# A gated recurrence and a quantized convolution block on eight cores: no wide GpSimd instruction, and the convolution as three scaled evictions by ScalarE

## Chip, cores and metric

One Trainium2 chip, all 8 NeuronCores. Each core runs the same program on its own batch row (4096 tokens of 1024 numbers); the cores don't talk to each other. The metric is device microseconds (us) of the slowest core. TensorE is PE in the rows, VectorE DVE, ScalarE ACT, GpSimd POOL, SyncE (which issues the DMAs) SP.

## The reference, cut to what matters

```python
# attention part: x is (8, 4096, 1024)
xn = layernorm(x)
u = xn @ W_in.T                              # 256 states
a, b, c, d = split(silu(xn @ W_sel_in.T) @ W_sel_out.T, 4)
h_t = sigmoid(a_t) * h_{t-1} + tanh(b_t) * u_t          # scan over the tokens
y = (tanh(c) * h + d_param * sigmoid(d) * u) @ W_out.T
x = x + layernorm(y)
# feed-forward part
h = act_quant(layernorm(x)) @ weight_quant(w1).T         # 4096 hidden rows
h = silu(depthwise_conv1d(h, conv_w, conv_b))            # over tokens, taps t-1, t, t+1
x = x + layernorm(act_quant(h) @ weight_quant(w2).T)
# act_quant: per token, round(x * 127 / max|x|); weight_quant: clip(round(w / mean|w|), -1, 1)
```

## The kernel before

Every engine has a queue that is written out in program order by `q.op`; an instruction waits on semaphores for the results it needs, and an engine takes its instructions strictly in that order.

**The attention part** goes over 32 groups of 128 tokens, in steps H. A step works on several groups at once: statistics and centring of group H (`ln1_stats`, `ln1_chain`, `ln1_center`), transposes of group H-1, and the end of group H-6 (`out_mm`, `out_stats`, `out_chain`, `out_res`). Two groups make a block of 256 tokens: in an odd step the block's projections (`usel_mm`) and, for an older block, the recurrence on VectorE (`recur`: the gates' scaling L351, the products L353 and L355, the scan L359, L362, L364); in an even step the gates' matmuls (`gates_mm`, L329). `out_res` (L396) on VectorE closes a group and frees the PSUM pair `pO` for the next group's `out_mm`. Between these, `next(work)` puts in one item of `weight_work`: a sum of absolute values (L517, ScalarE), or the rounding of 1024 columns of a weight (`rounded`, L503, GpSimd: times 1/mean, plus a constant that rounds) followed at the next item by a Sign activation (L508, ScalarE) into the fp8 weight. The two kinds alternate while w1 is rounded. The centring of L278 is a GpSimd instruction too. 31 roundings of w2 are left over for the feed-forward part, one in each of its first iterations.

**The feed-forward part** goes over 8 frames of 512 tokens, each with 32 chunks of 128 hidden rows; an iteration n takes one chunk. TensorE: `w1_mm(n)`, 8 matmuls into one of the two banks `bankW1` of `pO`, and `w2_mm(m)` with m = n-38, 8 matmuls of the frame before, which need the quantized piece m. `w1_mm(n)` waits until the eviction of chunk n-2 has freed its bank:

```python
q.wait("t", a_t2[4 * f + 3], a_ev[n - 2] if n >= 2 else None)
```

A chunk's convolution: ScalarE evicts the bank to `hp` (`evac`, L678), with two columns ahead of it that GpSimd copies from the frame before (`restore`, L684; `save` L690 keeps the last two). VectorE makes tap 0 with the bias from `hp` (`conv0`, L702), adds tap 2 (`conv2`, L709) and adds tap 1 (`conv1`, L714), which ScalarE has scaled from `hp` to `bt` (`tap1`, L695). Then for each pair of chunks Silu on ScalarE (`silu`, L721) and a running maximum and minimum on VectorE (`minmax`, L729). At a frame's end `absmax_comb` (L738, L740), four transposes (`absmax_T`, L746), `scales`, `bcast` (L766, L769) give the token scales, and the pieces are quantized in place by `quant_mul` (L782) and `quant_rnd` (L788), one piece an iteration, one ahead of `w2_mm`. `h4` is a ring of 72 chunks.

Along the way, per 8 iterations, one group of the next frame's input is quantized (L408 VectorE, L413, L433 and L450 ScalarE, L438 VectorE), and one output group of 128 tokens is finished: `fin_stats` (VectorE, L829 to L832), `fin_chain` (GpSimd, six instructions on one column, L846 to L852), `fin_apply` (ScalarE L858, then the residual add L862 on GpSimd), `fin_store`. The loop puts `fin_stats` at m = 8k, `fin_apply` at m = 8k+2.

Of the kernel before, what the change touches and what calls it, by code (L numbers as in the profile page):

```python
# [77 lines left out]
def build_program():  # L78
# [99 lines left out]
    with st_:  # L178
# [502 lines left out]
        def restore(s):

            f, c, b = s // 8, 4 * (s % 8), 4 * (s % 2)
            g_re[s] = G(lambda e: e.tensor_copy(hp3[:, b:b + 4, 0:2], hs4[:, (f + 1) % 2, c:c + 4, :]),  # L684
                        *((v_stt[4 * s - 5], a_bt[4 * s - 5]) if s >= 2 else ()),
                        g_sv[s - 8] if f else g_z)

        def save(s):
            f, c, b = s // 8, 4 * (s % 8), 4 * (s % 2)
            g_sv[s] = G(lambda e: e.tensor_copy(hs4[:, f % 2, c:c + 4, :], hp3[:, b:b + 4, 512:514]),  # L690
                        g_re[s - 8] if f else None, a_ev[4 * s + 3])

        def tap1(n):
            c = n % 32
            a_bt[n] = A(lambda e: e.activation(bt[n % 3][:, :], hp3[:, n % 8, 1:513], AF.Identity,  # L695
                                               scale=cwt[:, 3 * c + 1:3 * c + 2]),
                        v_cv[n - 3] if n >= 3 else None, a_ev[n], g_re[n // 4])

        def conv0(n):
            c, H_ = n % 32, h43[:, ring(n), :]  # L700
            old = n - NH4
            v_ts[n] = V(lambda e: e.tensor_scalar(H_, hp3[:, n % 8, 0:512], cwt[:, 3 * c:3 * c + 1],  # L702
                                                  cbt[:, c:c + 1], OP.mult, OP.add),
                        p_w2[32 * (old // 32) + 24 + (old % 32) // 4] if old >= 0 else None,
                        g_re[n // 4], a_ev[n])

        def conv2(n):
            c, H_ = n % 32, h43[:, ring(n), :]
            v_stt[n] = V(lambda e: e.scalar_tensor_tensor(  # L709
                H_, hp3[:, n % 8, 2:514], cwt[:, 3 * c + 2:3 * c + 3], H_, OP.mult, OP.add), v_ts[n])  # L710

        def conv1(n):
            H_ = h43[:, ring(n), :]
            v_cv[n] = V(lambda e: e.tensor_tensor(H_, H_, bt[n % 3][:, :], OP.add),  # L714
                        v_stt[n], a_bt[n])
# [157 lines left out]
        def last_hidden():  # L873
            cw3 = cwt.ap().rearrange("p (c j) -> p c j", j=3)
            h0, h1 = hs4[:, (NF - 1) % 2, :, 0], hs4[:, (NF - 1) % 2, :, 1]
            X0, X1 = hx[:, 0:32], hx[:, 32:64]
            t0 = V(lambda e: e.tensor_tensor(X0, h0, cw3[:, :, 0], OP.mult), g_sv[NW // 4 - 1])
            t1 = V(lambda e: e.tensor_tensor(X1, h1, cw3[:, :, 1], OP.mult))
            t0 = V(lambda e: e.tensor_tensor(X0, X0, cbt[:, :], OP.add), t0)
            t0 = V(lambda e: e.tensor_tensor(X0, X0, X1, OP.add), t0, t1)  # L880
# [195 lines left out]
```

How the kernel before makes its waits and increments, by code:

```python
    def wait(self, en, *toks):  # L46
        for s, v in self.fresh(en, toks):
            self.q[en].append(lambda e, S, s=s, v=v: e.wait_ge(S[s], v))
# [1 line left out]
    def op(self, en, f, *toks, inc=True, attach=True):  # L50
        need = self.fresh(en, toks)
        on = need.pop() if need and attach and en != "t" else None
        for s, v in need:
            self.q[en].append(lambda e, S, s=s, v=v: e.wait_ge(S[s], v))
        sem = self.OWN[en] if inc else None
        if inc:
            self.cnt[sem] = self.cnt.get(sem, 0) + 1
        def emit(e, S):
            i = f(e)
            if on:
                i = i.wait_op(S[on[0]], on[1], "sem-ge")
            if sem:
                i.then_inc(S[sem], 1)
        self.q[en].append(emit)
        return (sem, self.cnt[sem]) if inc else None
# [1 line left out]
    def dma(self, en, out, in_, sem, *toks):  # L68
        self.wait(en, *toks, (sem, self.cnt.get(sem, 0)))
        self.cnt[sem] = self.cnt.get(sem, 0) + 16
        self.q[en].append(lambda e, S: e.dma_start(out=out, in_=in_).then_inc(S[sem], 16))
        return (sem, self.cnt[sem])
```

## Time and profile before

| | |
|---|---|
| time before, median of 3 runs | 1368.49 us (1366.64 to 1368.83) |
| the profiled execution's own time | 1376.37 us |
| its span, slowest core (core 7) | 1374.8 us, mean granted TensorE clock 0.917 |
| the other cores' spans | 1359.7 to 1374.5 us |
| busy share of the span: PE, DVE, ACT, POOL | 87%, 81%, 59%, 35% |
| chain that ended last | PE 70%, DVE 14%, ACT 6%, DMA 5% |

All rows here and below are of core 7, the slowest. The attention part ends and the first `w1_mm` begins at 380.88 us; the first `w2_mm` (m = 0) begins at 498.30 us; the last `w1_mm` begins at 1272.76 us and the last `w2_mm` ends at about 1351 us. A busy share over the whole span mixes these stages, so the rows are read by stage. A timeline row gives start and length; where a row's length is more than the distance to the next start on the same engine, the two overlap, and the distance between starts is what an instruction costs its queue.

### The profile page before, as it was taken

How to read it: one execution, taken by the hardware profiler on the slowest of the kernel's cores; microseconds unless marked ns; L12 is line 12 of the kernel's file. 1: busy time of each engine (PE TensorE's matmuls, PEld its weight loads, DVE VectorE, ACT ScalarE, POOL GpSimd, SP SyncE). 2: the span in 40 equal slices, each digit the busy share in tenths (PEclk: the TensorE clock that was granted, in tenths of full speed). 3: DMA queues.
4: the chain of work that ended last, by engine and by line, in shares of the span. 5: the costliest groups of instructions: out<-in, count | busy, mean ns of one | idle time of the engine just before them, and what ended most of it. 6: DMA issues, size and time to landing. Idle time of an engine off the chain costs nothing.

```text
span 1374.8 us, 18804 instructions; the slowest of 8 cores (1359.7 to 1374.8 us)
## 1 busy us (share of the span) xinstructions
PE 1195.4 (87%) x6188; PEld 611.7 (44%) x6188; DVE 1119.2 (81%) x2303; ACT 811.5 (59%) x1093; POOL 476.7 (35%) x696
## 2 busy tenths in 40 slices
PE   0565778887477799999999999999999999999897
PEld 0444556665222234444444444444444444444442
DVE  1277788887679987899999999999999999988741
ACT  1785566565289955656666666665666666555101
POOL 2134465654257512223322233222332223221333
PEclk9988887777678778999999999999999999999999
DMA  9996687775275500211121111221112111111030
GB/s 208 330 333 236 211 266 249 266 246 198 82 209 172 156 25 18 78 60 47 47 76 57 52 47 47 77 62 46 46 59 65 62 31 31 54 39 31 31 92 32
DMA packets 42116, 153.86 MB, mean 112 GB/s; under 512 B 5028, under 2 KB 5028, under 8 KB 41764
## 3 DMA queue, kind: packets, MB, share of 16 engines
q1 hardware_dynamic: 41588, 150.03, 34.9%
q0 software_dynamic: 432, 2.62, 1.1%
q8 instruction: 51, 0.84, 0.2%
q14 instruction: 45, 0.37, 0.1%
HBM read 121.70 MB, written 33.55 MB: 113 GB/s over the span
## 4 chain that ended last, share of the span: by engine, by line
PE 70%; DVE 14%; ACT 6%; DMA 5%; issue 2%; POOL 1%; SPq 0%; POOLq 0%; ACTq 0%; DVEq 0%
PE pF L799 32%; PE pO L672 28%; PE pF L329 4%; DMA stg<-w1T 4%; PE pO L375 2%; DVE hsc L359 2%; DVE xs L396 2%; ACT w2q L508 1%; DVE ch L362 1%; DVE ysb L364 1%; DMA xs<-x 1%; ACT bt L695 1%; ACT hp L678 1%; PE pF L904 1%; DVE sm L383 1%
## 5 line engine op out<-in xcount | busy, mean ns | idle before, releaser
L672 PE MATMUL pO<-xqT,w1q 128*128 128x512 bf16 x2048 | 503.4, 391 | 29.5 <-ACT hp L678 20.5
L799 PE MATMUL pF<-w2q,h 128*128 128x512 fp8e4 x2048 | 484.4, 383 | 1.3 <-DVE h L788 1.3
L672 PEld LDWEIGHTS pO<-xqT,w1q 128*128 128x128 fp8e4 x2048 | 201.5, 100 | 286.3 <-issue 95.2
L678 ACT ACTIVATE hp<-pO 128x512 bf16<-128x512 f32 x256 | 152.3, 595 | 272.9 <-PE pO L672 272.5
L799 PEld LDWEIGHTS pF<-w2q,h 128*128 128x128 bf16 x2048 | 201.5, 99 | 244.4 <-issue 18.6
L709 DVE SCALAR_TENSOR_TENSOR h<-hp,cwt,h 128x512 bf16<-128x512 bf16 x256 | 234.8, 917 | 0.7
L695 ACT ACTIVATE bt<-hp,cwt 128x512 bf16<-128x512 bf16 x256 | 184.1, 719 | 6.2 <-ACT hp L678 0.4
L721 ACT ACTIVATE h<-h 128x1024 bf16<-128x1024 bf16 x128 | 134.9, 1054 | 47.4 <-DVE h L714 45.2
L846 POOL TENSOR_SCALAR sm<-sm 128x1 f32<-128x1 f32 (+1 forms) x33 | 16.9, 513 | 369.8 <-DVE sm L832 369.8
L714 DVE TENSOR_TENSOR h<-h,bt 128x512 bf16<-128x512 bf16 x256 | 117.6, 459 | 14.9 <-ACT bt L695 1.9
L702 DVE TENSOR_SCALAR h<-hp,cwt,cbt 128x512 bf16<-128x512 bf16 x256 | 109.3, 427 | 21.0 <-ACT hp L678 20.9
L782 DVE TENSOR_TENSOR h<-h,bc 128x512 bf16<-128x512 bf16 x256 | 115.9, 453 | 0.0
L862 POOL TENSOR_TENSOR yev<-yev,x2r 128x1024 f32<-128x1024 f32 (+1 forms) x33 | 79.2, 2401 | 67.6 <-ACT yev L858 67.6
L375 PE MATMUL pO<-woutT_b,ysb 128*128 128x512 bf16 x128 | 45.1, 489 | 63.2 <-DVE xs L396 60.1
L858 ACT ACTIVATE yev<-pF,sm 128x1024 f32<-128x1024 f32 (+1 forms) x33 | 39.6, 1200 | 78.6 <-POOL sm L852 78.6
L729 DVE TENSOR_TENSOR accN<-accN,h 128x1024 bf16<-128x1024 bf16 x120 | 84.4, 703 | 0.0
L729 DVE TENSOR_TENSOR accP<-accP,h 128x1024 bf16<-128x1024 bf16 x120 | 82.1, 684 | 0.0
L329 PE MATMUL pF<-selh,wsoT_b 128*128 128x256 bf16 x512 | 78.4, 327 | 3.3 <-ACT selh L322 3.3
L517 ACT ACTIVATE junk<-stg 128x1024 bf16<-128x1024 f32 x64 | 67.1, 1048 | 15.8 <-DMA stg<-w1T 14.7
L788 DVE TENSOR_SCALAR h<-h 128x512 bf16<-128x512 bf16 x256 | 73.7, 288 | 1.2
L690 POOL COPY hs<-hp 128x8 bf16<-128x8 bf16 x64 | 18.1, 283 | 161.4 <-ACT hp L678 161.4
L288 PE MATMUL pT<-identb,xn 128*128 128x128 bf16 x256 | 26.8, 267 | 48.1 <-ACT xn L281 48.1
(139 smaller groups left out, 1473.8 us busy)
## 6 DMA issues: line engine op xcount, KB each, us to landing
stg<-w1T SPq DMA_DIRECT2D x64, 512.0 KB, 12.9
xs<-x SPq DMA_DIRECT2D x32, 512.0 KB, 10.2
stg<-w2T SPq DMA_DIRECT2D x32, 512.0 KB, 7.5
x2c<-xs SPq DMA_DIRECT2D x32, 512.0 KB, 7.6
stgC<-w2T SPq DMA_DIRECT2D x32, 512.0 KB, 6.8
...
```

The source lines that it names most:

```text
L329: t = P(lambda e, gi_=gi_, m=m, k=k: e.matmul(pF[:, at + 256 * gi_:at + 256 * (gi_ + 1)], wsoT[:, 1024 * k + 128 * m:1024 * k + 128 * (m + ...
L672: p_w1[n] = P(lambda e, k=k: e.matmul(bankW1[n % 2], w1q[:, HD * k + 128 * c:HD * k + 128 * (c + 1)], xT[:, :, k, :], start=(k == 0), stop ...
L678: a_ev[n] = A(lambda e: e.activation(hp3[:, n % 8, 2:514], bankW1[n % 2], AF.Identity), *((v_stt[n - 8], a_bt[n - 8], g_sv[n // 4 - 2]) if ...
L695: a_bt[n] = A(lambda e: e.activation(bt[n % 3][:, :], hp3[:, n % 8, 1:513], AF.Identity, scale=cwt[:, 3 * c + 1:3 * c + 2]), v_cv[n - 3] i ...
L702: v_ts[n] = V(lambda e: e.tensor_scalar(H_, hp3[:, n % 8, 0:512], cwt[:, 3 * c:3 * c + 1], cbt[:, c:c + 1], OP.mult, OP.add), p_w2[32 * (o ...
L709: v_stt[n] = V(lambda e: e.scalar_tensor_tensor(H_, hp3[:, n % 8, 2:514], cwt[:, 3 * c + 2:3 * c + 3], H_, OP.mult, OP.add), v_ts[n])
L714: v_cv[n] = V(lambda e: e.tensor_tensor(H_, H_, bt[n % 3][:, :], OP.add), v_stt[n], a_bt[n])
L721: a_si[n] = a_si[n - 1] = A(lambda e: e.activation(pair(n), pair(n), AF.Silu), v_cv[n])
L729: t = V(lambda e: e.tensor_tensor(acc[:, :], acc[:, :], pair(n), o), mm_tok[which], a_si[n])
L782: q_tok[m] = V(lambda e: e.tensor_tensor(piece(m), piece(m), bc2[f % 2][:, 128 * g:128 * (g + 1)].unsqueeze(1).to_broadcast([128, 4, 128]) ...
L799: p_w2[m] = P(lambda e, c=c, jj=jj: e.matmul(pb[:, 512 * jj:512 * (jj + 1)], h43[:, ring(32 * f + c), 128 * g:128 * (g + 1)], w2q[:, D * c ...
L862: g_fo[Gx] = G(lambda e: e.tensor_tensor(Y[0:np_, :], Y[0:np_, :], X2[0:np_, 0:D], OP.add), x2_ld[Gx], a_fa[Gx])
```

## The change

Five edits. (1) The centring (`ln1_center`) and the weights' rounding (`rounded`) go from GpSimd to VectorE. (2) `evac` now issues three ScalarE instructions from the PSUM bank: tap 0 into `tp[.., 0, ..]`, tap 1 with the bias into `tp[.., 1, ..]`, both scaled by the chunk's tap weight, and tap 2 scaled into the ring `h4` itself; the bank is free after the third. `tap1` is gone. (3) VectorE adds the two `tp` parts per pair of chunks (`conv_first`, `conv_mid`, 1024 columns each) in place of `conv0`, `conv2`, `conv1` per chunk (512 columns). `restore` and `save` now run per pair. (4) The residual add of `fin_apply` goes from GpSimd to VectorE. (5) The ring `h4` has 68 chunks, the end of `last_hidden` three instructions fewer.

```diff
-NH4 = 72
+NH4 = 68
...
         def ln1_center(gi):
-            g_c[gi] = G(lambda e: e.tensor_scalar(X[:, 0:D], X[:, 0:D], nm, one1, OP.add, OP.mult), g_nm[gi])
+            g_c[gi] = V(lambda e: e.tensor_scalar(X[:, 0:D], X[:, 0:D], nm, None, OP.add), g_nm[gi])
...
-            wk_free[k] = t = G(lambda e: e.tensor_scalar(kf[:, :], src[:, :], scale, rcc,
+            wk_free[k] = t = V(lambda e: e.tensor_scalar(kf[:, :], src[:, :], scale, RC,
                                                          OP.mult, OP.add),
                                kw_free[r], landed[k], *toks)
...
         def evac(n):
-            a_ev[n] = A(lambda e: e.activation(hp3[:, n % 8, 2:514], bankW1[n % 2], AF.Identity),
-                        *((v_stt[n - 8], a_bt[n - 8], g_sv[n // 4 - 2]) if n >= 8 else ()), p_w1[n])
+            c, k = n % 32, tp5[:, n // 2 % 3, n % 2, :, :]
+            H_, old = h43[:, ring(n), :], n - NH4
+            A(lambda e: e.activation(k[:, 0, 2:514], bankW1[n % 2], AF.Identity,
+                                     scale=cwt[:, 3 * c:3 * c + 1]),
+              g_re[n // 2], v_cv[n - 6] if n >= 6 else None, g_sv[n // 2 - 3] if n >= 6 else None,
+              p_w1[n])
+            a_tp[n] = A(lambda e: e.activation(k[:, 1, 1:513], bankW1[n % 2], AF.Identity,
+                                               scale=cwt[:, 3 * c + 1:3 * c + 2],
+                                               bias=cbt[:, c:c + 1]))
+            a_ev[n] = A(lambda e: e.activation(H_, bankW1[n % 2], AF.Identity,
+                                               scale=cwt[:, 3 * c + 2:3 * c + 3]),
+                        p_w2[32 * (old // 32) + 24 + (old % 32) // 4] if old >= 0 else None)
...
+        def conv_first(n):
+            p3 = pair(n).rearrange("p (c t) -> p c t", c=2)
+            v_ad[n] = V(lambda e: e.tensor_tensor(p3, p3, tp5[:, n // 2 % 3, :, 0, 0:512], OP.add),
+                        g_re[n // 2], a_ev[n])
+
+        def conv_mid(n):
+            p3 = pair(n).rearrange("p (c t) -> p c t", c=2)
+            v_cv[n] = v_cv[n - 1] = V(
+                lambda e: e.tensor_tensor(p3, p3, tp5[:, n // 2 % 3, :, 1, 0:512], OP.add), v_ad[n])
...
-            g_fo[Gx] = G(lambda e: e.tensor_tensor(Y[0:np_, :], Y[0:np_, :], X2[0:np_, 0:D], OP.add),
+            g_fo[Gx] = V(lambda e: e.tensor_tensor(Y[0:np_, :], Y[0:np_, :], X2[0:np_, 0:D], OP.add),
                          x2_ld[Gx], a_fa[Gx])
...
-            if 0 <= n - 1 < NW:
-                tap1(n - 1)
             if n % 2 == 1 and 0 <= n - 2 < NW:
                 silu(n - 2)
...
-            cv = n - 1 if 0 <= n - 1 < NW else None
+            cv = n - 1 if n % 2 == 0 and 0 <= n - 1 < NW else None
...
-                conv0(cv)
+                conv_first(cv)
...
-                conv2(cv)
+                conv_mid(cv)
...
-            if cv is not None:
-                conv1(cv)
```

What the change puts where in the queues is shown at three places. First ScalarE in the first frame, iterations 3 and 4 of the feed-forward part; before, where L678 is the eviction, L433 the input's quantization, L508 the weight's Sign, L695 the scaled tap and L721 Silu:

```order
L678 ACTIVATE hp<-pO 128x512
L433 ACTIVATE kqB<-x2q_118,consts,sm 128x1024
L508 ACTIVATE w2q<-kw_66,consts 128x1024
L695 ACTIVATE bt_110<-hp,cwt 128x512
L678 ACTIVATE hp<-pO 128x512
L508 ACTIVATE w2q<-kw_67,consts 128x1024
L695 ACTIVATE bt_111<-hp,cwt 128x512
L721 ACTIVATE h_106<-h_106 128x1024
```

The same place of ScalarE's queue in the changed kernel, where L681, L685 and L688 are the three evictions (lines of the changed file, L432, L507 and L718 being the old L433, L508 and L721):

```order
L681 ACTIVATE tp<-pO,cwt 128x512
L685 ACTIVATE tp<-pO,cbt,cwt 128x512
L688 ACTIVATE h_106<-pO,cwt 128x512
L432 ACTIVATE kqB<-x2q_115,consts,sm 128x1024
L507 ACTIVATE w2q<-kw_66,consts 128x1024
L681 ACTIVATE tp<-pO,cwt 128x512
L685 ACTIVATE tp<-pO,cbt,cwt 128x512
L688 ACTIVATE h_106<-pO,cwt 128x512
L507 ACTIVATE w2q<-kw_67,consts 128x1024
L718 ACTIVATE h_106<-h_106 128x1024
```

An iteration's eviction and tap, two instructions, have become three, all ahead of the Sign. Second, VectorE in an odd step of the attention part, from the statistics of the group that ends to the recurrence's close (L384 to L395 are the old L385 to L396); in the changed kernel:

```order
L384 BN_STATS sm<-pO 128x6
L385 BN_AGGR sm<-sm 128x2
L277 TENSOR_SCALAR xs_73<-xs_73,nmean 128x1024
L294 COPY xinT_65<-pT 128x8x128
L502 TENSOR_SCALAR kw_67<-stg_103,wcons 128x1024
L350 TENSOR_SCALAR ad<-ad 128x512
L352 TENSOR_TENSOR bu<-bcg,u_sb_87 128x512
L354 SCALAR_TENSOR_TENSOR ad<-ad,u_sb_87 128x512
L358 SCALAR_TENSOR_TENSOR hsc_92<-ad,hsc_91,bu 128x256 x2
L361 TENSOR_TENSOR ch<-bcg,hsc_92 128x512
L363 SCALAR_TENSOR_TENSOR ysb_95<-ad,dp_48,ch 128x256 x2
L395 SCALAR_TENSOR_TENSOR xs_78<-pO,sm,xs_78 128x1024
```


Here the centring L277 and one rounding L502 stand newly ahead of the recurrence; the rest of the order is as it was. Third, VectorE after the last `w1_mm`, where only quantization (L779, L785, the old L782 and L788) and the finishing of groups are left, from one `fin_stats` on, in the changed kernel:

```order
L829 BN_AGGR sm<-sm 128x2
L779 TENSOR_TENSOR h_106<-h_106,bc_1_114 128x4x128
L785 TENSOR_SCALAR h_106<-h_106 128x4x128
L779 TENSOR_TENSOR h_106<-h_106,bc_1_114 128x4x128
L785 TENSOR_SCALAR h_106<-h_106 128x4x128
L859 TENSOR_TENSOR yev_123<-yev_123,x2r_125 128x1024
L779 TENSOR_TENSOR h_106<-h_106,bc_1_114 128x4x128
L785 TENSOR_SCALAR h_106<-h_106 128x4x128
```

The residual add L859 now stands in the middle of the eight quantizations between two `fin_stats`, two behind the first and six ahead of the next; before, nothing stood between them.

## Rows read from the trace of the kernel before

**Rows 1.** Windows by stage: busy us of each engine (instructions), granted clock, DMA share.

```profile
165.00:330.00 165.00, 133.45 (x936) 99.74 (x936) 143.64 (x220) 99.38 (x123) 98.84 (x131) 0.77 0.79 256
384.00:476.00 92.00, 71.38 (x283) 27.02 (x281) 87.13 (x141) 90.62 (x122) 60.55 (x51) 0.81 0.63 182
476.00:492.00 16.00, 12.02 (x44) 4.35 (x45) 14.68 (x33) 12.68 (x19) 2.07 (x6) 0.77 0.19 62
550.00:1270.00 720.00, 720.00 (x3506) 335.13 (x3504) 664.12 (x1472) 453.27 (x621) 200.13 (x319) 1.00 0.18 53
```

**Rows 2.** Timeline of PE, after the last w1_mm: start us, length us, what.

```profile
1292.55 58.87 PE L799 MATMUL pF<-w2q,h 128*128 128x512 fp8e4 x272
```

**Rows 3.** Groups by line, ACT, 384 to 476 us: count | busy us, mean ns | idle before.

```profile
L508 ACT ACTIVATE w2q<-kw,consts 128x1024 fp8e4<-128x1024 f32 x31 | 35.6, 1148 | 0.0
```

**Rows 4.** Timeline of ACT, first frame.

```profile
424.67 0.72 ACT L695 ACTIVATE bt<-hp,cwt 128x512 bf16<-128x512 bf16 x1
425.28 0.59 ACT L678 ACTIVATE hp<-pO 128x512 bf16<-128x512 f32 x1
425.76 1.02 ACT L450 ACTIVATE xqT<-pT 128x1024 bf16<-128x1024 bf16 x1
```

**Rows 5.** Groups by line, ACT, whole span: evictions without and with two column operands.

```profile
L858 ACT ACTIVATE yev<-pF,sm 128x1024 f32<-128x1024 f32 (+1 forms) x33 | 39.6, 1200 | 78.6 <-POOL sm L852 78.6
...
L345 ACT ACTIVATE ad<-pF 128x1024 f32<-128x1024 f32 x16 | 16.2, 1010 | 1.5 <-PE pF L329 1.3
```

**Rows 6.** Groups by line, DVE, whole span.

```profile
L709 DVE SCALAR_TENSOR_TENSOR h<-hp,cwt,h 128x512 bf16<-128x512 bf16 x256 | 234.8, 917 | 0.7
...
L729 DVE TENSOR_TENSOR accP<-accP,h 128x1024 bf16<-128x1024 bf16 x120 | 82.1, 684 | 0.0
```

**Rows 7.** Groups by line, DVE, 165 to 330 us, with GpSimd rounding.

```profile
L359 DVE TENSOR_TENSOR_SCAN hsc<-ad,hsc,bu 128x256 f32<-128x256 f32 x18 | 20.1, 1154 | 0.0
L362 DVE TENSOR_TENSOR ch<-bcg,hsc 128x512 f32<-128x512 bf16 x10 | 13.4, 1342 | 0.3
L364 DVE SCALAR_TENSOR_TENSOR ysb<-ad,dp,ch 128x256 bf16<-128x256 f32 x20 | 12.9, 685 | 0.4
```

**Rows 8.** Groups by line, DVE, 60 to 110 us, before any rounding.

```profile
L364 DVE SCALAR_TENSOR_TENSOR ysb<-ad,dp,ch 128x256 bf16<-128x256 f32 x4 | 1.8, 482 | 0.1
L359 DVE TENSOR_TENSOR_SCAN hsc<-ad,hsc,bu 128x256 f32<-128x256 f32 x2 | 1.4, 734 | 0.0
L362 DVE TENSOR_TENSOR ch<-bcg,hsc 128x512 f32<-128x512 bf16 x2 | 1.4, 692 | 0.1
...
L438 DVE TENSOR_SCALAR xqmA<-stgC,sm 128x1024 bf16<-128x1024 f32 x1 | 0.7, 745 | 0.0
```

**Rows 9.** Timeline of DVE, attention part, at an odd step's beginning.

```profile
267.73 0.70 DVE L383 BATCH_NORM_STATS2 sm<-pO 128x6 f32<-128x512 f32 x1 [2.17 <-PE pO L375]
```

**Rows 10.** Timeline of DVE, then of PE, at a frame's end.

```profile
608.18 0.42 DVE L740 TENSOR_TENSOR amax<-accP 128x512 bf16<-128x512 bf16 x1
...
608.84 0.39 PE L746 MATMUL pT<-identb,amax 128*128 128x128 bf16 x4
```

**Rows 11.** Timeline of DVE, then of ACT, after the last w1_mm.

```profile
1310.01 0.70 DVE L829 BATCH_NORM_STATS2 sm<-pF 128x6 f32<-128x512 f32 x1 [7.00 <-PE pF L799]
...
1315.49 0.42 DVE L782 TENSOR_TENSOR h<-h,bc 128x512 bf16<-128x512 bf16 x1
...
1316.15 0.42 DVE L782 TENSOR_TENSOR h<-h,bc 128x512 bf16<-128x512 bf16 x1
...
1351.45 0.70 DVE L829 BATCH_NORM_STATS2 sm<-pF 128x6 f32<-128x512 f32 x1 [8.26 <-PE pF L799]
...
1315.35 1.21 ACT L858 ACTIVATE yev<-pF,sm 128x1024 f32<-128x1024 f32 x1 [12.68 <-POOL sm L852]
...
1355.66 1.20 ACT L858 ACTIVATE yev<-pF,sm 128x1024 f32<-128x1024 f32 x1 [11.48 <-POOL sm L852]
```

**Rows 12.** Timeline of POOL, the span's last instruction.

```profile
1370.77 2.33 POOL L862 TENSOR_TENSOR yev<-yev,x2r 1x1024 f32<-1x1024 f32 x1 [1.31 <-ACT yev L858]
```

More of the change, by code:

```diff
@@ L157, in build_program @@
     xqT = [xqT0, sb("xqT1", 4096, BF16)]
-    hp = sb("hp", 8 * 514, BF16)
-    hs = sb("hs", 2 * 32 * 2, BF16)
-    bt = [sb("bt%d" % k, 512, BF16) for k in range(3)]
+    tp = sb("tp", 3 * 2 * 2 * 514, BF16)
+    hs = sb("hs", 2 * 32 * 2 * 2, BF16)
     accP = sb("accP", 1024, BF16)
@@ L648, in build_program @@
                                                          Z(NW), Z(NW), Z(NW))
-        g_re, g_sv = Z(NW // 4), Z(NW // 4)
+        g_re, g_sv = Z(NW // 2), Z(NW // 2)
+        a_tp, v_ad = Z(NW), Z(NW)
         v_q, p_w2 = Z(NW), Z(NW)
@@ L655, in build_program @@
         pairW2 = [pF[:, 0:1024], pF[:, 1024:2048]]
-        g_z = G(lambda e: e.memset(hs4[:, 1, :, :], 0.0))
+        g_z = G(lambda e: e.memset(hs5[:, 1, :, :, :], 0.0))
+        g_z2 = G(lambda e: e.memset(tp5[:, :, :, 1, 513:514], 0.0))
         def ring(n):
@@ L681, in restore @@
         def restore(s):
[L683 to L686, printed above, removed]
+            f, c = s // 16, 2 * (s % 16)
+            g_re[s] = G(lambda e: e.tensor_copy(tp5[:, s % 3, :, :, 0:2], hs5[:, (f + 1) % 2, c:c + 2, :, :]),
+                        v_cv[2 * s - 5] if s >= 3 else g_z2,
+                        g_sv[s - 3] if s >= 3 else None, g_sv[s - 16] if f else g_z)
@@ L688, in save @@
         def save(s):
[L689 to L715, printed above, removed]
+            f, c = s // 16, 2 * (s % 16)
+            g_sv[s] = G(lambda e: e.tensor_copy(hs5[:, f % 2, c:c + 2, :, :], tp5[:, s % 3, :, :, 512:514]),
+                        g_re[s - 16] if f else None, a_tp[2 * s + 1])
+        def conv_first(n):
+            p3 = pair(n).rearrange("p (c t) -> p c t", c=2)
+            v_ad[n] = V(lambda e: e.tensor_tensor(p3, p3, tp5[:, n // 2 % 3, :, 0, 0:512], OP.add),
+                        g_re[n // 2], a_ev[n])
@@ L873, in last_hidden @@
         def last_hidden():
[L874 to L880, printed above, removed]
+            h0, h1 = [hs5[:, (NF - 1) % 2, :, k, 0] for k in range(2)]
+            X0 = hx[:, 0:32]
+            t0 = V(lambda e: e.tensor_tensor(X0, h0, h1, OP.add), g_sv[NW // 2 - 1])
             t0 = A(lambda e: e.activation(X0, X0, AF.Silu), t0)
@@ L915, in build_program @@
             f1, s1 = n // 32, n % 32
-            if n < NW and n % 4 == 0:
-                restore(n // 4)
+            if n < NW and n % 2 == 0:
+                restore(n // 2)
             if n < NW:
@@ L984, in build_program @@
                     load_x2(Gx)
-            if n < NW and n % 4 == 3:
-                save(n // 4)
+            if n < NW and n % 2 == 1:
+                save(n // 2)
             if m >= 8 and m % 8 == 0 and m // 8 - 1 < NG:
```

4 lines of the change are left out of this document (2 added, 2 removed).

## Prediction

> **What bounds the kernel now.** I read the windows by stage first, since the shares of the whole span mix stages with different limits [rows 1]. From 550 to 1270 us TensorE is busy in all 720 us at full granted clock, VectorE in 92% of it and ScalarE in 63%: this stage is TensorE's. One matmul costs 58.87/272 = 0.216 us [rows 2], so 8 of them 1.73 us and an iteration of 16 about 3.45 us. Nothing that leaves VectorE is won here; the question is only what could make TensorE wait. From 384 to 476 us, the first frame, there is no w2 work yet, TensorE waits, and ScalarE is busy in 90.62 of 92 us: it evicts, scales, and makes the 31 Signs of the leftover w2 roundings [rows 3]. VectorE is at 87.13, but the reader should look at the timeline of ScalarE [rows 4], where each instruction starts before the one ahead has ended: ScalarE is the limit. In the attention part, 165 to 330 us, no engine is full; VectorE (87% busy) and TensorE (81%, granted 0.77) take turns in one chain, and GpSimd runs wide instructions beside it.
>
> **The first frame.** Between starts, L695 costs ScalarE 0.61 us and L678 0.48 [rows 4]; an eviction with two column operands (a scale and a bias of one number per partition, L858) takes 1.200 where one without takes 1.010 [rows 5], so a column operand costs 0.095. The three new evictions have one, two and one: 0.57 + 0.67 + 0.57 = 1.81 us, against 0.61 + 0.48 = 1.09 before: 0.72 more a chunk. For 31 chunks 22.3 us, of which the 1.4 us that ScalarE idled in the window hide a part: **+20.9**. Lower end: column operands free on PSUM reads, 3 x 0.48 - 1.09 = 0.35, +10; upper end: no overlap, 0.69 + 0.78 + 0.69 - 1.09 = 1.07, +32. I take the middle since the overlap of about 0.1 us is there on both kinds in the rows. The rounding moves to VectorE here and costs nothing: VectorE's convolution falls from three instructions a chunk, of which L709 alone takes 0.917, to two adds of 0.684 for a pair [rows 6], and a rounding of about 0.65 fits where L709 was; without that cover it would be 31 x 0.65 = 20 us on VectorE.
>
> From 476 us to the first w2 matmul VectorE is the fuller engine (14.68 of 16 us [rows 1]), and the frame's maximum hangs on it. Seven chunks get cheaper on VectorE and 0.72 dearer on ScalarE. Between -5 (VectorE's relief counts) and +5 (7 x 0.72, ScalarE's load counts) I take **-2**.
>
> **The attention part.** With wide GpSimd work beside it the recurrence is slower than without: scan 1.154 against 0.734 (two a block), L362 1.342 against 0.692, L364 0.685 against 0.482 (two) [rows 7, 8]. If that goes with the wide instructions, a block wins 0.84 + 0.65 + 0.41 = 1.90 us on the chain. But one centring and one rounding now stand ahead of the recurrence in the odd step. A VectorE instruction of their kind, L438, takes 0.745 [rows 8]; with the overlap of neighbours I put 0.65 for each, 1.30 a block. Net -0.6 for each of the 9 blocks (18 scans) in these 165 us: **-5.4**. The even step's centring and rounding fall into the idle time at the end of it, 2.17 us before the next statistics [rows 9]; without that gap they would be 1.3 us a block, +12. Lower end: all additions hidden, -1.90 x 9 = -17. Upper end below, among the rivals. For the blocks outside this stretch, which wait for loads or have little rounding, I put 0.
>
> **The steady stage.** ScalarE gets 0.72 us more for each of some 205 chunks (720/3.5): 453 + 148 = 601 of 720 us, 83%. The bank of chunk n is wanted again 5.2 us after its matmuls end (three groups of 1.73), and the three evictions take 1.8 of that. So 0 for TensorE, by the cover of 17% free time. The wait that gets new neighbours is the frame's maximum: it was ready at 608.60, when TensorE came to its transposes at 608.84 [rows 10], 0.24 us of slack. In the same iterations VectorE now waits for `fin_apply`, which stands behind three evictions, and does the residual add, and everything behind it in its queue, the quantization and the pair's adds, waits too. For six such frame ends I take 0.5 us late each, **+3**; bounds 0 (the time VectorE saves elsewhere covers it) and 6 x 1.2 = +7 (the whole add).
>
> **After the last w1_mm.** The residual add blocks VectorE until ScalarE is done with the group, and six quantizations are behind it. ScalarE began 5.34 us after the group's last matmul when VectorE quantized beside GpSimd's chain, and 4.21 us after it when VectorE idled [rows 11]. With two quantizations ahead I take 4.6. Then 1.2 for ScalarE, 1.2 for the add (an estimate: twice L362's 0.692 for half the columns, less a fixed part), 0.66 for a quantization (1315.49 to 1316.15): the fifth piece is ready 7.7 us after the group's end, and TensorE wants it at 4 x 1.73 = 6.9. 0.8 us for each of four groups: **+3.2** (0.4 to 1.5 each: +1.6 to +6). The very last add was 2.33 us on GpSimd [rows 12] and ends the span: 1.2 on VectorE, **-1.1**. On such an add the Trainium skill (GPSIMD Engine Reference, Engine selection) says plainly that elementwise work belongs on VectorE, at about half the time. The trace agrees on GpSimd's price [rows 12], but by the rule alone every moved add would be a gain of 1.1 us, where the queue makes a loss of four of them.
>
> **Sum:** 20.9 - 2 - 5.4 + 3 + 3.2 - 1.1 = +18.6 us. On the profiled execution's 1376.4 us that is 1395; it ran 7.9 us over the median of the runs, 1368.5, so for the runs I predict **1387 us** (+1.4%).
>
> **Rivals.**
> 1. The attention part pays for it all: faster. With 1.90 us a block less contention TensorE's gaps shorten, and its granted clock, 0.77 there, rises. At 0.95 its 133 busy us would shrink by 133 x (1 - 0.77/0.95) = 25 us: 18.6 - 25 = -6, 1362 us. It decides from about 21 us on, a clock of 0.91. Against it: two thirds of what the recurrence wins is given back by the additions, and TensorE's waits for VectorE stay. Chance 0.09.
> 2. The attention part gets slower: VectorE, 143.6 of 165 us busy, takes two centrings and 2.5 roundings a block, 2.9 us, and gives back 1.9; in its strict order a rounding can also wait for a weight or a Sign. If all is on the chain, +1.0 x 9 = +9 instead of -5.4: 1401 us. Against it: the gap in the even step [rows 9]. Chance 0.15.
> 3. ScalarE binds the steady stage too. It does when a chunk costs 1.30 us more instead of 0.72 (453 + 205 x 1.30 = 720). At 1.45, evictions of 0.85 us, TensorE waits 30 us there and the first frame costs 23 more: 1440 us. No row has so long an eviction of 512 columns. Chance 0.06. The Trainium skill (ScalarE: Activation LUTs, Rules for kernel authors) speaks against the change in this sense: multiply and add belong on VectorE, up to three times faster per element in bf16. By that rule alone all 256 chunks would lose, 256 x 0.72 = 184 us; ScalarE's free 37% from 550 to 1270 us [rows 1] leaves it the first frame only.
> 4. The terms cancel: the additions are hidden (-12 more) and the waits at frame ends and groups don't come (-6): 1369 us, no measurable change. Chance 0.08.
>
> **How the numbers follow.** The forecast has 0.62 (1377 to 1397 us), rivals 1 to 4 have 0.09, 0.15, 0.06 and 0.08. 0.2%, 2.7 us, is about what a measurement can tell here: faster 0.09, same 0.08, slower 0.83. The range 1369 to 1403 takes in rival 2, the bounds of the first frame (+10 to +32) and half of rival 4; what is left out is rivals 1 and 3.
>
> **What would show it.** In the profile after: ScalarE full from about 384 us until the last Sign, and that stretch some 113 us long instead of 92, with no idle between evictions; evictions of about 0.69, 0.78 and 0.69 us; recurrence rows at 0.73, 0.69 and 0.48; TensorE without idle at full clock to 1270 us and beyond, save half a microsecond at frame ends; four gaps of about 0.8 us before L799 after the last w1_mm, released by VectorE. I am wrong if ScalarE has idle time in the first frame, if the attention part ends over 15 us earlier, or if L672 waits for ScalarE in the steady stage.

## The result, and the profile after

The changed kernel takes 1388.47 us in the median of its runs, the kernel before 1368.42 beside it: a ratio of 1.0138, 95% interval 1.0120 to 1.0156, so 20 us slower, where 1387 was predicted. Some executions run with one die of the chip at a lower clock and take 40 us and more longer: times and ratios below leave them out, but before's own runs beside the different kernels still differ by up to 0.003 in their mean, so a difference of that size between two ratios says nothing.

The profiled core of before had a lower granted clock than six of the others (0.917 against 0.955 on core 3), so stages are compared here by the median over all eight cores, and rows of before, where new ones are shown, are of core 3, as are all rows of the other kernels. The stages run from the start of the first w1_mm over the start of the last Sign, of the first w2_mm and of the last w1_mm to the end of the last w2_mm and to the end of the last store's issue (us; medians of one execution's eight cores):

| kernel | ratio to before | first w1_mm | to last Sign | to first w2_mm | to last w1_mm | to end of w2_mm | to the last store |
|---|---|---|---|---|---|---|---|
| before | 1 | 379.4 | 94.7 | 22.4 | 765.5 | 77.9 | 22.1 |
| after | 1.0138 | 372.4 | 116.2 | 20.8 | 768.7 | 81.7 | 21.0 |
| add_late | 1.0080 | 372.2 | 115.9 | 20.8 | 766.2 | 77.6 | 21.0 |
| add_gpsimd | 1.0105 | 372.1 | 116.2 | 20.8 | 766.2 | 79.9 | 22.1 |
| centre_round_gpsimd | 1.0173 | 377.4 | 116.2 | 21.6 | 768.7 | 81.3 | 21.0 |
| centre_gpsimd | 1.0105 | 370.6 | 115.9 | 20.8 | 768.7 | 81.2 | 21.0 |
| no_columns | 1.0054 | 370.5 | 104.6 | 21.9 | 767.8 | 83.0 | 21.0 |
| third_vector | 1.0037 | 373.4 | 103.2 | 20.3 | 768.7 | 82.0 | 21.0 |
| third_vector_add_late | 0.9979 | 374.2 | 104.2 | 20.5 | 766.2 | 77.6 | 21.0 |
| third_late_centre_gpsimd | 0.9995 | 373.4 | 103.9 | 20.9 | 766.2 | 77.6 | 21.0 |
| four_evictions | 1.0567 | 375.2 | 133.6 | 24.7 | 808.1 | 82.6 | 21.0 |
| old_convolution | 1.0002 | 376.7 | 94.7 | 21.9 | 769.7 | 81.3 | 21.0 |
| attention_only | 0.9962 | 375.7 | 94.8 | 22.6 | 765.4 | 77.9 | 22.1 |
| attention_round_last_add | 0.9952 | 372.5 | 94.5 | 21.8 | 765.4 | 78.7 | 20.9 |

Of the last six columns the first scatters by some 6 us from core to core in every kernel, the others mostly by 2 us or less. After against before: -7.0, +21.5, -1.6, +3.2, +3.8, -1.1 us.

Windows of after (busy us of PE, PEld, DVE, ACT, POOL; clock), which answer to [rows 1]: attention part, first frame, steady stage.

```profile
165.00:330.00 165.00, 120.20 (x973) 93.36 (x972) 158.71 (x273) 101.29 (x128) 49.84 (x93) 0.91 0.84 266
384.00:491.00 107.00, 62.28 (x264) 23.94 (x262) 63.22 (x109) 107.00 (x146) 8.74 (x36) 0.94 0.47 144
550.00:1250.00 700.00, 697.00 (x3398) 324.62 (x3396) 490.56 (x1064) 564.50 (x803) 136.50 (x384) 1.00 0.16 53
```

ScalarE is busy in all 107 us of the first frame, VectorE in 59%. Timeline of ScalarE there, against [rows 4]:

```profile
426.88 0.90 ACT L681 ACTIVATE tp<-pO,cwt 128x512 bf16<-128x512 f32 x1
427.45 1.00 ACT L685 ACTIVATE tp<-pO,cbt,cwt 128x512 bf16<-128x512 f32 x1
428.11 0.92 ACT L688 ACTIVATE h<-pO,cwt 128x512 bf16<-128x512 f32 x1
428.68 1.38 ACT L507 ACTIVATE w2q<-kw,consts 128x1024 fp8e4<-128x1024 f32 x1
```

The starts lie 0.57, 0.66 and 0.57 us apart: 1.80 a chunk, against 1.09 before. VectorE's groups in the attention part (165 to 330 us), against [rows 7]:

```profile
L502 DVE TENSOR_SCALAR kw<-stg,wcons 128x1024 f32<-128x1024 f32 x24 | 17.9, 745 | 0.0
L358 DVE TENSOR_TENSOR_SCAN hsc<-ad,hsc,bu 128x256 f32<-128x256 f32 x20 | 13.9, 737 | 0.0
...
L277 DVE TENSOR_SCALAR xs<-xs,nmean 128x1024 f32<-128x1024 f32 x18 | 12.6, 700 | 0.0
...
L363 DVE SCALAR_TENSOR_TENSOR ysb<-ad,dp,ch 128x256 bf16<-128x256 f32 x20 | 8.8, 481 | 0.3
L361 DVE TENSOR_TENSOR ch<-bcg,hsc 128x512 f32<-128x512 bf16 x10 | 6.9, 692 | 0.3
```

The recurrence has the short rows of [rows 8]; the two new instructions fill what that frees. From scan to scan a block takes 17.04 us (median of the cores, eight blocks from the sixth block's scan on), 17.90 before. The 17.90 mixes two kinds of cores: four took 17.6 to 17.7 us, at a granted clock of 0.88 or 0.89 from 165 to 330 us, and four 18.1, at 0.76 or 0.77. TensorE's waits from 520 to 1262 us (total, times, longest), and its timeline after the last w1_mm, where [rows 2] had one run without a gap:

```profile
PE pT L743 <- DVE sm L425: 2.9, 5, 0.6
```

```profile
1311.49 13.97 PE L796 MATMUL pF<-w2q,h 128*128 128x512 fp8e4 x64 [0.88 <-DVE h L785]
1326.42 13.97 PE L796 MATMUL pF<-w2q,h 128*128 128x512 fp8e4 x64 [0.96 <-DVE h L785]
1341.35 13.97 PE L796 MATMUL pF<-w2q,h 128*128 128x512 fp8e4 x64 [0.96 <-DVE h L785]
1356.29 7.07 PE L796 MATMUL pF<-w2q,h 128*128 128x512 fp8e4 x32 [0.96 <-DVE h L785]
```

VectorE's timeline around the first of these gaps, and the span's last add, against [rows 11, 12]:

```profile
1303.74 0.70 DVE L826 BATCH_NORM_STATS2 sm<-pF 128x6 f32<-128x512 f32 x1 [0.77 <-PE pF L796]
...
1306.29 0.29 DVE L785 TENSOR_SCALAR h<-h 128x512 bf16<-128x512 bf16 x1
1309.45 1.23 DVE L859 TENSOR_TENSOR yev<-yev,x2r 128x1024 f32<-128x1024 f32 x1 [2.87 <-ACT yev L855]
1310.59 0.42 DVE L779 TENSOR_TENSOR h<-h,bc 128x512 bf16<-128x512 bf16 x1
1311.05 0.29 DVE L785 TENSOR_SCALAR h<-h 128x512 bf16<-128x512 bf16 x1
...
1382.72 1.21 DVE L859 TENSOR_TENSOR yev<-yev,x2r 1x1024 f32<-1x1024 f32 x1 [3.85 <-ACT yev L855]
```

VectorE stands still for 2.87 us ahead of the add, and only behind it come the L779 and L785 of the fifth piece, for which TensorE waits until 1311.49.

### The profile page after: what moved, and what is told of

It is laid out like the page before. It is cut to its first block, busy times and chain, and to the rows that moved or that the text cites. A ratio compares the mean times of both kernels' runs of the same rounds, so it can differ in the third digit from the quotient of the medians.

```text
span 1385.7 us, 18543 instructions; the slowest of 8 cores (1378.2 to 1385.7 us)
## 1 busy us (share of the span) xinstructions
PE 1161.9 (84%) x6188; PEld 597.3 (43%) x6188; DVE 945.3 (68%) x1917; ACT 972.6 (70%) x1349; POOL 263.4 (19%) x696
## 4 chain that ended last, share of the span: by engine, by line
PE 60%; DVE 19%; ACT 11%; DMA 5%; issue 3%; POOL 2%; SPq 0%; POOLq 0%; ACTq 0%; DVEq 0%
PE pF L796 28%; PE pO L673 26%; DMA stg<-w1T 4%; DVE xs L395 2%; PE pF L328 2%; ACT w2q L507 2%; ACT tp L685 2%; ACT tp L681 2%; DVE hsc L358 1%; ACT h L688 1%; PE pO L374 1%; DMA xs<-x 1%; DVE sm L382 1%; DVE sm L384 1%; PE pT L444 1%
## 5 line engine op out<-in xcount | busy, mean ns | idle before, releaser
L673 PE MATMUL pO<-xqT,w1q 128*128 128x512 bf16 x2048 | 491.5, 384 | 57.7 <-ACT h L688 47.7
L681 ACT ACTIVATE tp<-pO,cwt 128x512 bf16<-128x512 f32 x256 | 185.9, 726 | 148.8 <-PE pO L673 137.9
L685 ACT ACTIVATE tp<-pO,cbt,cwt 128x512 bf16<-128x512 f32 x256 | 209.9, 820 | 0.0
L688 ACT ACTIVATE h<-pO,cwt 128x512 bf16<-128x512 f32 x256 | 187.5, 732 | 0.0
L706 DVE TENSOR_TENSOR h<-h,tp 128x1024 bf16<-128x1024 bf16 x128 | 88.3, 689 | 138.2 <-ACT h L688 138.2
L718 ACT ACTIVATE h<-h 128x1024 bf16<-128x1024 bf16 x128 | 141.2, 1103 | 31.8 <-DVE h L712 31.7
L701 POOL COPY hs<-tp 128x8 bf16<-128x8 bf16 x128 | 28.7, 225 | 580.6 <-ACT tp L685 569.4
L779 DVE TENSOR_TENSOR h<-h,bc 128x512 bf16<-128x512 bf16 x256 | 105.4, 412 | 0.0
L712 DVE TENSOR_TENSOR h<-h,tp 128x1024 bf16<-128x1024 bf16 x128 | 87.8, 686 | 0.0
L859 DVE TENSOR_TENSOR yev<-yev,x2r 128x1024 f32<-128x1024 f32 (+1 forms) x33 | 40.4, 1225 | 64.1 <-ACT yev L855 64.1
L785 DVE TENSOR_SCALAR h<-h 128x512 bf16<-128x512 bf16 x256 | 75.6, 295 | 5.0
L437 DVE TENSOR_SCALAR xqmB<-kqB,sm 128x1024 bf16<-128x1024 f32 x28 | 21.0, 751 | 68.8 <-ACT kqB L432 68.8
L328 PEld LDWEIGHTS pF<-selh,wsoT_b 128*128 128x128 bf16 x512 | 57.8, 114 | 16.0 <-issue 3.2
```

The lines of the kernel that those rows point to most:

```text
L328: t = P(lambda e, gi_=gi_, m=m, k=k: e.matmul(pF[:, at + 256 * gi_:at + 256 * (gi_ + 1)], wsoT[:, 1024 * k + 128 * m:1024 * k + 128 * (m + ...
L673: p_w1[n] = P(lambda e, k=k: e.matmul(bankW1[n % 2], w1q[:, HD * k + 128 * c:HD * k + 128 * (c + 1)], xT[:, :, k, :], start=(k == 0), stop ...
L681: A(lambda e: e.activation(k[:, 0, 2:514], bankW1[n % 2], AF.Identity, scale=cwt[:, 3 * c:3 * c + 1]), g_re[n // 2], v_cv[n - 6] if n >= 6 ...
L685: a_tp[n] = A(lambda e: e.activation(k[:, 1, 1:513], bankW1[n % 2], AF.Identity, scale=cwt[:, 3 * c + 1:3 * c + 2], bias=cbt[:, c:c + 1]))
L688: a_ev[n] = A(lambda e: e.activation(H_, bankW1[n % 2], AF.Identity, scale=cwt[:, 3 * c + 2:3 * c + 3]), p_w2[32 * (old // 32) + 24 + (old ...
L706: v_ad[n] = V(lambda e: e.tensor_tensor(p3, p3, tp5[:, n // 2 % 3, :, 0, 0:512], OP.add), g_re[n // 2], a_ev[n])
```

## The experiments

**Residual add** (add_gpsimd, add_late). On GpSimd again, or on VectorE two iterations later:

```diff
-            g_fo[Gx] = V(lambda e: e.tensor_tensor(Y[0:np_, :], Y[0:np_, :], X2[0:np_, 0:D], OP.add),
+            g_fo[Gx] = G(lambda e: e.tensor_tensor(Y[0:np_, :], Y[0:np_, :], X2[0:np_, 0:D], OP.add),
```

> The changed kernel with the residual add back on GpSimd, all else as changed. Theory: the add on VectorE holds up the quantizations behind it; with it gone the four gaps after the last w1_mm (0.88, 0.96, 0.96, 0.96 us) and the waits of 0.58 us at frame ends go, together about -4.4 and -4.4, and the last add costs 1.1 more: -7.7, about 1381 us, 1.008 of the kernel before. Rival: the gaps come from the fuller ScalarE and stay: +1.1, about 1389.5 us, 1.015.

```diff
-            if m >= 11 and m % 8 == 3 and (m - 11) // 8 < NG:
-                fin_store((m - 11) // 8)
...
+            if m >= 12 and m % 8 == 4 and (m - 12) // 8 < NG:
+                fin_add((m - 12) // 8)
+            if m >= 13 and m % 8 == 5 and (m - 13) // 8 < NG:
+                fin_store((m - 13) // 8)
```

> The changed kernel with the residual add still on VectorE, but two iterations later in its queue (the store and the next load two later too). Theory: the price is the wait of the add for ScalarE's fin_apply, 2.87 us with the quantizations queued behind it, not the add's own 1.2 us; then the gaps go here too and the last add stays cheap: -8, about 1380.5 us, 1.009 of the kernel before. Rival: VectorE's 1.2 us for the add is the price wherever it stands: some 0.9 us a group stay, about 1388 us, 1.014.

add_late: 1381.45 us, 1.0080 (1.0053 to 1.0107); the four gaps and the waits at frame ends are gone, -2.5 and -4.0 us. So it was the place in VectorE's order, not the add. Timeline of VectorE in add_late: the quantizations now stand ahead of the add.

```profile
1301.71 0.29 DVE L785 TENSOR_SCALAR h<-h 128x512 bf16<-128x512 bf16 x1
1303.82 1.23 DVE L863 TENSOR_TENSOR yev<-yev,x2r 128x1024 f32<-128x1024 f32 x1 [1.81 <-ACT yev L855]
```

add_gpsimd: 1385.35 us, 1.0105 (1.0077 to 1.0133), 4 us less good than expected. The four gaps are gone too, but 2.3 us more than in add_late are lost behind the last w1_mm. GpSimd's and VectorE's timelines there:

```profile
1286.32 2.87 POOL L859 TENSOR_TENSOR yev<-yev,x2r 128x1024 f32<-128x1024 f32 x1 [0.70 <-ACT yev L855]
```

```profile
1286.89 2.84 DVE L726 TENSOR_TENSOR accN<-accN,h 128x1024 bf16<-128x1024 bf16 x1
1289.66 0.41 DVE L779 TENSOR_TENSOR h<-h,bc 128x512 bf16<-128x512 bf16 x1
```

An instruction that takes 0.69 us elsewhere takes 2.84 beside GpSimd's add and ends 0.54 us after it. It is one of the last maxima of the last frame; the quantization and the rest of the maximum stand behind it and come 2.1 us later, and TensorE waits 2.13 us for them.

**Attention part** (centre_round_gpsimd, centre_gpsimd). After, with both back on GpSimd, or the centring alone:

```diff
-            g_c[gi] = V(lambda e: e.tensor_scalar(X[:, 0:D], X[:, 0:D], nm, None, OP.add), g_nm[gi])
+            g_c[gi] = G(lambda e: e.tensor_scalar(X[:, 0:D], X[:, 0:D], nm, one1, OP.add, OP.mult), g_nm[gi])
...
-            wk_free[k] = t = V(lambda e: e.tensor_scalar(kf[:, :], src[:, :], scale, RC,
+            wk_free[k] = t = G(lambda e: e.tensor_scalar(kf[:, :], src[:, :], scale, rcc,
```

> The changed kernel with the centring and the rounding of the weights back on GpSimd, in the attention part and in the first frame. Theory: the recurrence's rows go back to 1.14, 1.34 and 0.66 us and a block from 17.00 to about 17.6 us, the first w1_mm comes some 1 to 5 us later, and the first frame keeps its length of about 116 us, since ScalarE sets it: 1389 to 1393 us, 1.015 to 1.018 of the kernel before. Rival: VectorE's rounding costs in the first frame and in the blocks that wait for loads, so that this kernel is faster than the changed one: under 1385 us, below 1.012.

> The changed kernel with only the centring back on GpSimd, the rounding stays on VectorE. Theory: it is the rounding on GpSimd that lies beside the recurrence, so the recurrence's rows stay near 0.74, 0.69 and 0.48 us, and a block loses two centrings of VectorE: 16.2 to 17.0 us instead of 17.04, 0 to -7 in all, 1382 to 1388 us. Rival: any wide GpSimd instruction in the block slows VectorE beside it: rows of 0.9 us or more for the scan, a block of 17.3 to 17.7, 1391 to 1394 us.

With both: 1393.70 us, 1.0173 (1.0140 to 1.0207); scan 1.139, L361 1.342, a block 17.67 us, the first w1_mm 5.0 us later, the first frame unchanged: as the theory had it. With the centring alone: 1385.55 us, 1.0105 (1.0074 to 1.0135), a block 16.92. VectorE's groups there (165 to 330 us):

```profile
L354 DVE SCALAR_TENSOR_TENSOR ad<-ad,u_sb 128x512 f32<-128x512 f32 x10 | 15.2, 1523 | 0.0
L358 DVE TENSOR_TENSOR_SCAN hsc<-ad,hsc,bu 128x256 f32<-128x256 f32 x20 | 13.8, 730 | 0.0
```

The scan is short, as expected, but one instruction a block, L354 (0.686 in after), now lasts 1.523: 0.84 us, against two centrings saved on VectorE. That only the rounding lies beside the recurrence was too simple: the centring lies beside it too, and what is made longer is whichever VectorE instruction of this kind (two operands in SBUF) meets a wide GpSimd instruction.

**First frame** (no_columns, third_vector, third_vector_add_late, third_late_centre_gpsimd). Evictions without column operands:

```diff
-                                     scale=cwt[:, 3 * c:3 * c + 1]),
+                                     scale=0.5),
```

> The changed kernel with the three evictions scaled by a constant 0.5 and without the bias (so the convolution's weights and bias are left out). Theory: a column operand costs ScalarE 0.095 us, four a chunk, which counts in the first frame alone: starts 0.48 us apart, -0.38 x 31 = -11.8 us, about 1376.7 us, 1.006 of the kernel before; nothing in the steady stage. Rival: column operands are free and the whole price is the third eviction: 1388.5 us, 1.014.

1376.8 us, 1.0054 (1.0028 to 1.0079). The evictions start 0.48 us apart, and the frame is 11.6 us shorter: 11.6 / (31 x 4) = 0.094 for a column operand, 0.095 in the prediction. Then the third tap by VectorE, in the first frame alone:

```diff
+        def third(n):
+            a_ev[n] = V(lambda e: e.scalar_tensor_tensor(
+                H_, bankW1[n % 2], cwt[:, 3 * c + 2:3 * c + 3],
+                tp5[:, n // 2 % 3, n % 2, 0, 0:512], OP.mult, OP.add), g_re[n // 2], a_tp[n])
```

> The changed kernel, where for the 31 chunks of the first frame (n < 32) VectorE makes the third tap and the first add in one instruction straight from the bank, so that ScalarE evicts twice instead of three times. Theory (ScalarE alone sets the first frame): 0.57 us a chunk goes, from 3.70 to 3.13, -17.7 us, about 1371 us, 1.001 of the kernel before. Rival: VectorE, with some 2.6 us of work a chunk and everything in its order, becomes the limit at 3.4 to 3.5 us a chunk: -6 to -9, about 1381 us, 1.009.

> The same with the residual add two iterations later in VectorE's order. The two causes lie in different stretches and should add: -17.7 and -6.5 (late add: 2.45 before the last w1_mm and 4.0 behind it), about 1364 us, 0.997 of the kernel before: faster than both. Rival: VectorE limits the first frame, then 1374 us, 1.004.

third_vector: 1376.0 us, 1.0037 (1.0017 to 1.0057); the frame is 13.0 us shorter, between theory and rival. Its window 384 to 470 us:

```profile
384.00:470.00 86.00, 56.85 (x236) 22.67 (x234) 65.55 (x111) 82.73 (x106) 12.65 (x34) 0.92 0.53 172
```

ScalarE now idles 3.3 us, most of it waiting for w1_mm (3.0 us); TensorE in turn waits 28.9 us for the third tap, since VectorE now gives the bank back. With the late add: 1370.34 us, 0.9979 (0.9962 to 0.9997): the two add up. That it is faster than before is not shown: its stages in the table add up to 1.7 us more than before's. With the centring on GpSimd as well:

> The kernel with the third tap on VectorE in the first frame and the late residual add, with the centring back on GpSimd. Theory: what these did alone adds up: 1370.3 less 1.7 to 3 us, about 1368 us, 0.996 of the kernel before. Rival: first w1_mm doesn't move, 0.998.

1368.40 us, 0.9995 (0.9967 to 1.0022): 2 us less, near the theory's 1368, but its first w1_mm comes only 0.8 us earlier, and it is not told apart from the one without.

**A fourth eviction** into a tile that nobody reads:

```diff
+            a_x4[n] = A(lambda e: e.activation(xtra[n % 2][:, :], bankW1[n % 2], AF.Identity,
+                                               scale=cwt[:, 3 * c:3 * c + 1]),
+                        a_x4[n - 2] if n >= 2 else None)
```

> The changed kernel with a fourth scaled eviction of each bank into a spare tile that nobody reads: 0.57 us more for each chunk. Theory: the first frame grows by 31 x 0.57 = 17.7 us; in the steady stage ScalarE goes from 81 to about 97% and still hides behind TensorE, so 0 to 2 us there: about 1407 us, 1.028 of the kernel before. Rival (ScalarE's free time in the steady stage is not there when TensorE wants the bank): TensorE waits for the bank in every chunk or at each frame's end, 10 us or more from first w2 to last w1_mm: over 1416 us, 1.035.

1449.32 us, 1.0567 (1.0543 to 1.0592): the first frame grew by 17.4 us as expected, but the steady stage by 39.5, and there the theory fell. The rival's sign came (over 10 us), but the bank that it named is not what TensorE waits for, and ScalarE is not full: it is busy in 639 of the 700 us from 550 to 1250 us. Waits there (total, times, longest), VectorE's for the residual add in after, then the same and TensorE's in four_evictions:

```profile
DVE yev L859 <- ACT yev L855: 43.0, 25, 2.0
```

```profile
DVE yev L863 <- ACT yev L859: 48.4, 23, 2.4
PE pF L800 <- DVE h L789: 25.5, 35, 1.3
```

In after TensorE has no wait of this second kind. Timeline of one of them in four_evictions, VectorE, then TensorE; L859 is `fin_apply`, L863 the residual add, L783 and L789 the quantization of a piece:

```profile
847.73 1.23 DVE L863 TENSOR_TENSOR yev<-yev,x2r 128x1024 f32<-128x1024 f32 x1 [2.38 <-ACT yev L859]
...
850.00 0.41 DVE L783 TENSOR_TENSOR h<-h,bc 128x512 bf16<-128x512 bf16 x1
850.45 0.29 DVE L789 TENSOR_SCALAR h<-h 128x512 bf16<-128x512 bf16 x1
...
850.89 1.89 PE L800 MATMUL pF<-w2q,h 128*128 128x512 fp8e4 x8 [1.27 <-DVE h L789]
```

Most iterations keep their 3.45 us. But `fin_apply` now stands behind four evictions in ScalarE's queue, VectorE stands still for 2.38 us at the add, and the piece behind the add comes late. By the distances between TensorE's starts (core 3) this costs 1.43 us at a time and 24.6 us in all, at 18 places; 6.9 more go behind the input's quantization, where VectorE (L438) waits for ScalarE (L433) in the same way, and 5 at frame ends. By the trace it is thus the add's place in VectorE's order again, and not a full ScalarE; a kernel with four evictions and the late add, which would show it, was not run.

**The old convolution without wide GpSimd work.** Before, with the change's own lines for the centring, every rounding and the residual add:

```diff
-            g_c[gi] = G(lambda e: e.tensor_scalar(X[:, 0:D], X[:, 0:D], nm, one1, OP.add, OP.mult), g_nm[gi])
+            g_c[gi] = V(lambda e: e.tensor_scalar(X[:, 0:D], X[:, 0:D], nm, None, OP.add), g_nm[gi])
...
-            wk_free[k] = t = G(lambda e: e.tensor_scalar(kf[:, :], src[:, :], scale, rcc,
+            wk_free[k] = t = V(lambda e: e.tensor_scalar(kf[:, :], src[:, :], scale, RC,
...
-            g_fo[Gx] = G(lambda e: e.tensor_tensor(Y[0:np_, :], Y[0:np_, :], X2[0:np_, 0:D], OP.add),
+            g_fo[Gx] = V(lambda e: e.tensor_tensor(Y[0:np_, :], Y[0:np_, :], X2[0:np_, 0:D], OP.add),
```

> The kernel before with centring, every rounding and the residual add on VectorE, and its old convolution (one eviction and one scaled copy by ScalarE, three instructions by VectorE). Theory: the first frame is as long as with three evictions, since VectorE takes ScalarE's place as the limit there: 85.3 busy of 91 us (core 3), plus 31 roundings of 0.75, is 108 us and more; in the steady stage VectorE goes from 93% to 96% and TensorE begins to wait. 1385 to 1400 us, 1.012 to 1.023 of the kernel before. Rival: the three evictions are the whole loss, and without them the first frame stays under 100 us: about 1370 us, 1.001.

1370.33 us, 1.0002 (0.9979 to 1.0026). The theory fell, and the rival held: the first frame takes 94.7 us, as before, though VectorE makes 31 roundings more. Of the theory's second clause only the end came: TensorE waits, and the steady stage is 4.2 us longer and the stage behind the last w1_mm 3.4, as with the change's early add; the attention part wins 2.7. But VectorE did not get fuller there: from 550 to 1250 us (core 3) it is busy 626.6 of 700 us, 648.8 before, although it now makes the adds. VectorE's groups from 384 to 470 us, first in before (core 3), then here:

```profile
L709 DVE SCALAR_TENSOR_TENSOR h<-hp,cwt,h 128x512 bf16<-128x512 bf16 x28 | 29.6, 1056 | 0.5
L702 DVE TENSOR_SCALAR h<-hp,cwt,cbt 128x512 bf16<-128x512 bf16 x28 | 17.9, 638 | 0.0
```

```profile
L709 DVE SCALAR_TENSOR_TENSOR h<-hp,cwt,h 128x512 bf16<-128x512 bf16 x28 | 21.0, 749 | 0.5
L503 DVE TENSOR_SCALAR kw<-stgC,wcons 128x1024 f32<-128x1024 f32 x28 | 20.9, 748 | 0.0
...
L702 DVE TENSOR_SCALAR h<-hp,cwt,cbt 128x512 bf16<-128x512 bf16 x28 | 11.4, 408 | 0.1
```

Without GpSimd's rounding beside them these two lose 0.31 and 0.23 us a chunk; that and some on the maxima pay for most of VectorE's 0.75, and its busy time in these 86 us stays at 81.4 and 81.6 us. A rounding on GpSimd had cost VectorE nearly as much as one of its own.

**The attention part alone.** Before, with the centring as above and the rounding of w1 (k < 96) on VectorE:

```diff
-            wk_free[k] = t = G(lambda e: e.tensor_scalar(kf[:, :], src[:, :], scale, rcc,
+            E, rc_ = (V, RC) if k < 96 else (G, rcc)
+            wk_free[k] = t = E(lambda e: e.tensor_scalar(kf[:, :], src[:, :], scale, rc_,
```

> The kernel before with the centring and the rounding of w1 on VectorE, that is in the attention part alone; the rounding of w2, the convolution and the residual add as before. Theory: the attention part gains what the changed kernel's does, the first w1_mm comes 7 us earlier (median of the cores), nothing else moves: about 1361.5 us, 0.995 of the kernel before. Rival: a core's first w1_mm scatters by 6 us from core to core, and only the 0.64 to 0.86 us a block are real, less 3 us at the start: 1366 us, 0.998.

1364.5 us, 0.9962 (0.9936 to 0.9988), the first w1_mm 3.7 us earlier, a block 17.04: between theory and rival. The last kernel moves of before only that rounding and the very last add:

```diff
-            g_fo[Gx] = G(lambda e: e.tensor_tensor(Y[0:np_, :], Y[0:np_, :], X2[0:np_, 0:D], OP.add),
+            g_fo[Gx] = (V if Gx == NG else G)(lambda e: e.tensor_tensor(Y[0:np_, :], Y[0:np_, :], X2[0:np_, 0:D], OP.add),
```

> The kernel before with the rounding of w1 on VectorE and, of the residual adds, the very last one; the centring and all else stay on GpSimd. Theory: without the roundings beside it the recurrence keeps its short rows, and VectorE is spared two centrings a block: the first w1_mm comes 8.8 us earlier, and 1.1 us are won at the end: about 1358.5 us, 0.993 of the kernel before. Rival: as for the kernel with the attention part alone, 1365 us, 0.997.

1361.76 us, 0.9952 (0.9925 to 0.9978), the first w1_mm 6.9 us earlier, 1.2 won at the end: between theory and rival, and the lowest median here. It is faster than before and after, but not told apart from attention_only, whose interval overlaps.

## Why the prediction was right

The stages, forecast and measured (medians of the cores): **first frame** +20.9, +21.5. **To the first w2_mm** -2 (picked between -5 and +5, so its hit says little), -1.6. **Attention part** -5.4, -7.0. **Frame ends** +3, +3.2. **After the last w1_mm** +3.2, +3.8. **Last add** -1.1, -1.1. Together +18.6 and +18.8; the medians of the runs differ by 20.0.

- First frame: ScalarE was the limit and stayed it, and the price of a chunk, 0.72, came as 0.71. That it was the evictions, and they alone, is shown from both sides: a fourth adds 17.4 us, the third taken away gives back 13.0, the old convolution all of it, and the rounding back on GpSimd nothing (116.2). The Trainium skill (ScalarE: Activation LUTs, What ACT_TABLE_LOAD costs) gives about 93 ns for each per-partition operand; no_columns agrees, 94.
- One clause of that step was wrong: that VectorE's rounding needs the cover of a cheaper convolution, and would cost 20 us without it. It rested on L709's 0.917 [rows 6], which held GpSimd's share; old_convolution shows no cost.
- Attention part: the rows became 0.737, 0.692 and 0.481, as forecast, and a block went by -0.6 against the cores of before with the higher clock, just what stood there (-0.86 in the medians). That the whole came near is luck in part: the blocks outside the stretch, put at 0, were not 0, and what they lost and won about cancels. The first ones lost 2.9 us up to the sixth block's scan (median 178.2 to 181.1), the last two, from the 14th block's scan to the 16th's, won some 2 (37.1 to 35.0).
- The loss in the first blocks has two main places. From the third to the fourth block's scan every core takes 26.0 to 26.4 us, 24.2 to 25.0 before. On core 0 the recurrence was short there before too (two scans in 1.39, L362 0.69), so nothing is won, and two centrings and two roundings (0.62 and 0.66 between starts) come on top; 0.8 of these 2.6 us comes back, since the old L438 had lasted 1.53 beside GpSimd and takes 0.75. The next distance goes from 18.7 to 20.8 (medians). On core 3 it goes from 17.1 to 21.7, where 32 gate matmuls took 6.08 us at a granted clock of 0.54 (150 to 160 us), 3.66 at full clock before. But five cores of before had 0.61 to 0.78 there and took 18.4 to 19.3, against 17.1 on the three at 0.99 or 1.00: a low clock there goes with about 2 us more in either kernel and explains only part of core 3's loss. What else lengthens this block, and why the clock falls there, is open.
- Frame ends: five waits of 0.58 us for VectorE, where 0.5 was put. They go when the add is moved; 0.75 of the 3.2 us stays in both such kernels. On core 3 the transposes still have to wait for the frame's maximum: six times they start 0.47 us after the matmul ahead of them began, 0.22 before, and 0.8 us of this comes back at the transposes behind them.
- After the last w1_mm: ScalarE began 4.47 us after the group (4.6 forecast), the add took 1.23 (1.2), the gaps are 0.88 and 0.96 (0.8).
- The steady stage was TensorE's, with ScalarE at 81% (83% forecast). But rival 3's threshold, 1.30 us more a chunk, is where ScalarE would be full, and the stage loses before that: at 1.29, with a fourth eviction, it lost 39.5 us with ScalarE busy 91%, by the trace because instructions of VectorE wait for ScalarE with TensorE's pieces queued behind them. Where between 0.72 and 1.29 the loss begins was not measured. Rival 1's gain did not come: its 0.77 was the clock of four cores in that one execution. From 165 to 330 us the other four had 0.88 or 0.89 before, and all eight have 0.90 to 0.92 after. Nor did rivals 2 and 4.
